# A routed expert layer in fp32: the 64-row part of the up-projection in pairs on row halves, its bias in the activation, and expert 0 up-projected for all tokens at once

### What is the reference?

```python
h = h + ffn(layernorm(h))            # h: 512 tokens x 192

def ffn(x, Ws, bs, W1, b1, W2, b2):  # 9 experts, hidden width 768
    route_prob = softmax(xt @ Ws + bs)
    p, routes = max(route_prob), argmax(route_prob)
    h = gelu(einsum('td,edf->tef', xt, W1) + b1)
    out = einsum('tef,efd->ted', h, W2) + b2
    common = out[:, 0, :]            # expert 0, for every token
    sel = out[token, routes[token]]
    return where(routes == 0, common, p * sel + (1 - p) * common)
```

### What was edited?

The 64 low features of the up-projection now lie on partitions 0 to 63 for even chunks and on 64 to 127 for odd ones, and the matmuls of an even and an odd chunk follow each other, each on its half of the array's rows and into another PSUM bank. The activations' low features are copied to both halves. The bias is no longer a row of the contraction; it is transposed once, early in the kernel, and added by ScalarE as the bias of the Gelu, which becomes six operations of 128 columns for a routed expert. Expert 0 is up-projected with all 512 tokens as the moving operand, two chunks at a time, with six Gelus of 512 columns. The logits are computed with tokens on the partitions directly, without the copy and the transpose. The order of TensorE's work around the routing is new as well. The low weights are loaded in two DMAs for each expert, with runs of 128 elements.

```diff
+        def l1_bank(j, f):
+            return 2 * ((j + 1) % 2) + f % 2
+
+        def l1_cols(f):
+            return slice(f // 2 * P, (f // 2 + 1) * P)
+
+        def low_rows(src):
+            return src.rearrange("k (g two m) -> two k g m", two=2, m=P)
...
+            sp.dma_start(b1r[:], w1b_d[:, KB]).then_inc(b1_loaded, 16)
             for e in range(NE):
-                sp.dma_start(w1[0:P, e, 0], w1a_d[e]).then_inc(expert_loaded[e], 16)
-                sp.dma_start(w1[0:KB + 1, e, 1], w1b_d[e]).then_inc(expert_loaded[e], 16)
+                sp.dma_start(w1a[:, e], w1a_d[e]).then_inc(expert_loaded[e], 16)
+                for half in range(2):
+                    sp.dma_start(w1b[half * KB:(half + 1) * KB, e],
+                                 low_rows(w1b_d[e, 0:KB])[half]).then_inc(expert_loaded[e], 16)
...
-            pool.wait_ge(mean_set, 1)
-            pool.memset(xr[KB:KB + 1, :, 1], 1.0).then_inc(ones_row_set, 1)
-            pool.wait_ge(ones_row_set, 1)
...
+            act.wait_ge(b1_turned, 1)
+            act.activation(b1[:], ps[:, 4, 0:NE * FC].rearrange("p (f e) -> p e f", e=NE), ACT.Copy).then_inc(b1_ready, 1)
...
+            for half in range(2):
+                act.wait_ge(u2T_ready[half], 2)
+                act.activation(uT[KB:P, 1, HALF[half]], uT[0:KB, 1, HALF[half]], ACT.Copy).then_inc(u2T_doubled, 1)
...
-            def hidden(s):
-
-                act.wait_ge(hidden_ready, s + 1)
-                if s >= 2:
-                    act.wait_ge(down_ready, s - 1)
-                act.activation(hT[:, s % 2].rearrange("p (g f) -> p g f", g=2), ps[:, l1_banks(s), 0:FH],
-                               ACT.Gelu).then_inc(gelu_ready, 1)
-
-            for s in range(STEPS):
-                hidden(s)
-                if s == 1:
+            def hidden0(f):
+
+                act.wait_ge(hidden0_ready, f // 2 + 1)
+                act.activation(hT0[:, f], ps[:, f % 4], ACT.Gelu, bias=b1[:, 0, f:f + 1]).then_inc(gelu0_ready, 1)
+
+            def hidden(j, bias):
+
+                act.wait_ge(hidden_ready, j + 1)
+                if j >= 2:
+                    act.wait_ge(down_ready, TILES + j - 1)
+                for f in range(FC):
+                    last = act.activation(hT[:, j % 2, f * P:(f + 1) * P], ps[:, l1_bank(j, f), l1_cols(f)], ACT.Gelu,
+                                          bias=bias[:, f:f + 1])
+                last.then_inc(gelu_ready, 1)
+
+            act.wait_ge(b1_ready, 1)
+            for f in range(FC):
+                hidden0(f)
+                if f == 3:
                     act.wait_ge(shares_turned, 1)
                     act.activation(coefT[:], ps[0:NE, 6], ACT.Copy).then_inc(coefT_ready, 1)
+            for j in range(NR):
+                hidden(j, b1[:, j + 1])
...
-            dve.wait_ge(logits_projected, 1)
-            dve.tensor_copy(part[:, 0:P], ps[:, 7, 0:P]).then_inc(logits_copied, 1)
             dve.wait_ge(logits_ready, 1)
-            logit_rows = ps[:, 6, 0:P].rearrange("p (t e) -> p t e", e=QW)[:, :, 0:NE]
+            logit_rows = ps[:, 7, 0:P].rearrange("p (t e) -> p t e", e=QW)[:, :, 0:NE]
             bsb = vec[:, V_BS:V_BS + NE].unsqueeze(1).to_broadcast([P, TILES, NE])
...
                 dve.tensor_copy(xr[:, j % 2, 0], ps[:, 6 + j % 2, 0:P]).then_inc(rowsT_ready, 1)
-                dve.tensor_copy(xr[0:KB, j % 2, 1], ps[0:KB, 6 + j % 2, P:2 * P]).then_inc(rowsT_ready, 1)
+                for half in range(2):
+                    dve.tensor_copy(xr[half * KB:(half + 1) * KB, j % 2, 1],
+                                    ps[0:KB, 6 + j % 2, P:2 * P]).then_inc(rowsT_ready, 1)
...
+            pe.wait_ge(consts_loaded, 16)
+            pe.wait_ge(b1_loaded, 16)
+            for f in range(FC):
+                last = pe.transpose(ps[:, 4, f * NE:(f + 1) * NE], b1r[:, f * P:(f + 1) * P], ident[0:NE, 0:NE])
+            last.then_inc(b1_turned, 1)
...
-            pe.wait_ge(consts_loaded, 16)
+            pe.wait_ge(b1_ready, 1)
...
-            for k, rows in enumerate((slice(0, P), slice(0, KB))):
-                for i in range(TILES):
-                    last = mm(ps[i * QW:(i + 1) * QW, 7, 0:P], ws[rows, k], uT[rows, k, i * P:(i + 1) * P],
-                              start=(k == 0), stop=(k == 1), skip_group_check=True, tile_position=(0, i * QW))
-            last.then_inc(logits_projected, 1)
+            for i in range(TILES):
+                for k, rows in enumerate((slice(0, P), slice(0, KB))):
+                    last = mm(ps[:, 7, i * QW:i * QW + NE], uT[rows, k, i * P:(i + 1) * P], ws[rows, k, 0:NE],
+                              start=(k == 0), stop=(k == 1))
+            last.then_inc(logits_ready, 1)
             def turn_rows(j):
                 pe.wait_ge(rows_gathered[j % NR], 16 * (j // NR + 1))
                 if j >= 2:
-                    pe.wait_ge(rowsT_ready, 2 * (j - 1))
+                    pe.wait_ge(rowsT_ready, 3 * (j - 1))
                 b = 6 + j % 2
                 pe.transpose(ps[:, b, 0:P], xg[:, j % NR, 0:P], ident)
                 pe.transpose(ps[0:KB, b, P:2 * P], xg[:, j % NR, P:D], ident).then_inc(rows_turned, 1)
-            def hidden(s):
-
-                if s >= TILES:
-                    pe.wait_ge(rowsT_ready, 2 * (s - TILES + 1))
-                    xa, xb = xr[:, s % 2, 0], xr[0:KB + 1, s % 2, 1]
-                else:
-                    xa, xb = uT[:, 0, s * P:(s + 1) * P], uT[0:KB + 1, 1, s * P:(s + 1) * P]
-                if s >= 2:
-                    pe.wait_ge(gelu_ready, s - 1)
-                pe.wait_ge(expert_loaded[expert(s)], 48)
-                w = w1[:, expert(s)]
+            def hidden0(g):
+
+                if g == 0:
+                    pe.wait_ge(expert_loaded[0], 64)
+                    pe.wait_ge(u2T_doubled, 2)
+                if g == 2:
+                    pe.wait_ge(gelu0_ready, 2)
+                for f in (2 * g, 2 * g + 1):
+                    mm(ps[:, f % 4], w1a[:, 0, f * P:(f + 1) * P], uT[:, 0], start=True, stop=False)
+                for half in range(2):
+                    r = slice(half * KB, (half + 1) * KB)
+                    last = mm(ps[:, (2 * g + half) % 4], w1b[r, 0, g], uT[r, 1], start=False, stop=True,
+                              tile_position=(half * KB, 0))
+                last.then_inc(hidden0_ready, 1)
+
+            def down0(i):
+
+                if i == 0:
+                    pe.wait_ge(gelu0_ready, FC)
+                if i >= 2:
+                    pe.wait_ge(result_ready, i - 1)
                 for f in range(FC):
-                    c = slice(f * P, (f + 1) * P)
-                    o = ps[:, 2 * (s % 2) + f // 3, f % 3 * P:(f % 3 + 1) * P]
-                    mm(o, w[:, 0, c], xa, start=True, stop=False)
-                    last = mm(o, w[0:KB + 1, 1, c], xb, start=False, stop=True)
-                last.then_inc(hidden_ready, 1)
-
-            def down(s):
-
-                pe.wait_ge(gelu_ready, s + 1)
-                if s >= 2:
-                    pe.wait_ge(result_ready, s - 1)
-                for f in range(FC):
-                    last = mm(ps[:, 4 + s % 2, 0:D], hT[:, s % 2, f * P:(f + 1) * P], w2[:, expert(s), f],
+                    last = mm(ps[:, 4 + i % 2, 0:D], hT0[:, f, i * P:(i + 1) * P], w2[:, 0, f],
                               start=(f == 0), stop=(f == FC - 1))
                 last.then_inc(down_ready, 1)
-            pe.wait_ge(ones_row_set, 2)
-            hidden(0)
-
-            pe.wait_ge(logits_copied, 1)
-            pe.transpose(ps[:, 6, 0:P], part[:, 0:P], ident).then_inc(logits_ready, 1)
-            hidden(1)
+            def hidden(j):
+
+                pe.wait_ge(rowsT_ready, 3 * (j + 1))
+                if j < 2:
+                    pe.wait_ge(gelu0_ready, 2 * j + 4)
+                else:
+                    pe.wait_ge(gelu_ready, j - 1)
+                if j < NR:
+                    pe.wait_ge(expert_loaded[j + 1], 64)
+                e = expert(j)
+                for f in range(FC):
+                    mm(ps[:, l1_bank(j, f), l1_cols(f)], w1a[:, e, f * P:(f + 1) * P], xr[:, j % 2, 0],
+                       start=(f < 2), stop=False, skip_group_check=True)
+                for f in range(FC):
+                    r = slice(f % 2 * KB, (f % 2 + 1) * KB)
+                    last = mm(ps[:, l1_bank(j, f), l1_cols(f)], w1b[r, e, f // 2], xr[r, j % 2, 1],
+                              start=False, stop=True, skip_group_check=True, tile_position=(f % 2 * KB, 0))
+                last.then_inc(hidden_ready, 1)
+
+            def down(j):
+
+                pe.wait_ge(gelu_ready, j + 1)
+                pe.wait_ge(result_ready, TILES + j - 1)
+                for f in range(FC):
+                    last = mm(ps[:, 4 + j % 2, 0:D], hT[:, j % 2, f * P:(f + 1) * P], w2[:, expert(j), f],
+                              start=(f == 0), stop=(f == FC - 1))
+                last.then_inc(down_ready, 1)
+
+            hidden0(0)
```

(75 more changed lines are left out.)

### What did one profiled run look like?

How to read it: one execution, slowest core, us unless ns; L and a number is a source line. 1 busy time by engine, 2 the same in 40 slices (tenths; PEclk the granted TensorE clock), 3 DMA queues, 4 the chain that set the end, 5 groups by cost and what they waited for, 6 DMA issues and landing times.

```text
span 155.9 us, 2349 instructions
## 1 busy us (share of the span) xinstructions
PE 136.1 (87%) x870; PEld 109.8 (70%) x870; DVE 78.7 (50%) x223; ACT 51.2 (33%) x94; POOL 51.2 (33%) x57
## 2 busy tenths in 40 slices
PE   6809939999799999867999899999989999999940
PEld 3207717885345456557993798998979999999930
DVE  0046999916974685899468168845110222221010
ACT  0327992001062699912435162201022032022200
POOL 2000789207000080894000000037727727231240
PEclk9965996999999999995599999999999999999995
DMA  4999999999999881000000300002482212010000
GB/s 110 374 417 409 395 231 323 339 321 309 311 312 298 249 238 41 0 0 0 4 0 0 101 0 6 0 0 71 86 252 51 57 32 52 25 38 6 3 28 16
DMA packets 8477, 21.47 MB, mean 138 GB/s; under 512 B 1385, under 2 KB 3360, under 8 KB 8464
## 3 DMA queue, kind: packets, MB, share of 16 engines
q1 hardware_dynamic: 6592, 16.96, 34.4%
q0 software_dynamic: 1152, 1.93, 5.6%
q10 hardware_dynamic: 720, 2.40, 4.2%
HBM read 19.75 MB, written 1.97 MB: 139 GB/s over the span
## 4 chain that ended last, share of the span: by engine, by line
PE 60%; DVE 16%; ACT 8%; DMA 8%; issue 4%; SPq 1%; POOL 0%; POOLq 0%; DVEq 0%
PE ps L1137 15%; PE ps L1127 11%; PE ps L1128 10%; DMA arena<-wtok_dram 8%; PE ps L952 5%; DVE arena L659 5%; PE ps L1007 4%; DVE arena L743 3%; PE ps L1082 3%; PE ps L930 2%; PE ps L993 2%; PE ps L1049 2%; PE ps L1041 2%; PE ps L1161 1%; ACT arena L523 1%
## 5 line engine op out<-in xcount | busy, mean ns | idle before, releaser
L1137 PE MATMUL ps<-w,arena 128*128 128x192 f32 x144 | 25.3, 327 | 0.0
L587 ACT ACTIVATE arena<-ps 128x768 f32<-128x768 f32 x12 | 9.6, 811 | 44.2 <-PE ps L1128 27.8
L1137 PEld LDWEIGHTS ps<-w,arena 128*128 128x128 f32 x144 | 23.1, 190 | 0.2 <-issue 0.2
L659 DVE SCALAR_TENSOR_TENSOR arena<-arena,vec 128x192 f32<-128x192 f32 x32 | 19.5, 653 | 4.6 <-ACT arena L482 4.2
L952 PE MATMUL ps<-arena 128*128 128x193 f32 x64 | 14.8, 389 | 6.9 <-DVE arena L659 6.9
L952 PEld LDWEIGHTS ps<-arena 128*128 128x128 f32 x64 | 12.7, 226 | 9.3 <-issue 6.5
L405 POOL DMA_INDIRECT arena<-expert_rows,tok_u x8 | 7.9, 983 | 33.9 <-DVE tok_w L880 31.8
L1127 PE MATMUL ps<-xr,w 128*128 128x128 f32 x96 | 18.6, 275 | 0.5 <-issue 0.5
L1128 PE MATMUL ps<-xr,w 65*128 65x128 f32 x96 | 18.7, 274 | 0.1
L960 PE MATMUL ps<-ones,mean 128*128 128x512 f32 x30 | 16.0, 682 | 2.2 <-POOL mean L347 1.3
L903 DVE SCALAR_TENSOR_TENSOR arena<-ps,arena 128x192 f32<-128x192 f32 x8 | 3.3, 418 | 28.8 <-PE ps L1137 19.8
(11 more groups left out here) (180 smaller groups left out, 212.4 us busy)
## 6 DMA issues: line engine op xcount, KB each, us to landing
w<-w_dram SPq DMA_DIRECT2D x9, 576.0 KB
arena<-wtok_dram SPq DMA_DIRECT2D x8, 480.0 KB, 13.2
w<-w1a_dram SPq DMA_DIRECT2D x9, 384.0 KB
arena<-xT_dram ACTq DMA_DIRECT2D x4, 512.0 KB, 8.7
w<-w1b_dram SPq DMA_DIRECT2D x9, 195.0 KB
win<-win_dram SPq DMA_DIRECT2D x1, 676.5 KB, 18.0
token_base<-h SPq DMA_DIRECT2D x1, 386.0 KB
expert_rows<-u SPq DMA_DIRECT2D x1, 384.0 KB, 2.6
```

The lines of the kernel that those rows point to most:

```text
L587: act.activation(hT[:, s % 2].rearrange("p (g f) -> p g f", g=2), ps[:, l1_banks(s), 0:FH], ACT.Gelu).then_inc(gelu_ready, 1)
L659: ins = dve.scalar_tensor_tensor(wc[:, t, 0:D], wtok[:, t, s], g, wc[:, t, 0:D], ALU.mult, ALU.add)
L1137: last = mm(ps[:, 4 + s % 2, 0:D], hT[:, s % 2, f * P:(f + 1) * P], w2[:, expert(s), f], start=(f == 0), stop=(f == FC - 1))
```

### How long did it take before?

| what | value |
| --- | --- |
| median of 3 runs | 158.07 us (157.75 to 158.12) |
| the profiled execution | 157.75 us, span in the trace 155.9 us |
| TensorE matmuls | 136.1 us busy, 87% of the span |
| VectorE | 78.7 us, 50% |
| ScalarE | 51.2 us, 33% |
| GpSimd | 51.2 us, 33% |
| down-projections (L1137), x144 | 25.3 us |
| up-projections on gathered rows (L1127 and L1128), x96 each | 18.6 and 18.7 us |
| up-projections of expert 0 (L1127 and L1128), x48 each | 9.6 and 9.3 us |
| granted TensorE clock, mean | 0.935 of full speed |

### What did the forecast say?

From the routed experts on, TensorE was taken to bound the kernel nearly without a gap. 158.1 - 5.4 (pairs) - 1.2 (earlier first routed expert) = 151.5 us, taken as 151.8 for small new waits, range 150.3 to 157.0.

### Did it help?

Slower: a run takes 2.5% more time than it did.

The changed kernel took 162.19 us (median of ten executions) where the kernel before took 158.10 us: a ratio of 1.025, 95% interval 1.023 to 1.027. It is slower. Two of its ten executions fell in a slower state of the chip (near 167.4 us) and are left out of the ratio; the other eight took 161.54 to 162.68 us.

What follows compares the result with a forecast made beforehand.

Steps and rivals of the forecast that it cites:

- the new form of the logits: Before the experts: without copy, transpose and up-projection in between, VectorE starts on the logits near 88.3 instead of 90.27 us.
- The six Gelus: Routed experts: an expert's six short Gelus have the 1.95 us of the down-projection before them to hide behind.
- The pairs: Routed up-projections: paired 64-row matmuls run together, 0.67 instead of 1.34 us for each of eight experts, 5.4 us in all.
- Expert 0's saving: Before the routed experts: expert 0 drops from 10.7 to 7.7 us of TensorE; first routed expert starts 1.2 us earlier.
- The rival that the prediction named: Up-projections: pairs do not run together, expert 0 takes 10.3 us and delays the gathers, about 159.4 us; slower had 0.13.
- The token numbers: Routing: their matmul, behind expert 0's first two down-projections, comes near 102.1 instead of 101.17 us, first gather near 104.8.

### Why was the prediction wrong?

The forecast was 151.8 us, faster by 4%; the changed kernel took 162.2 us where the one before took 158.1, slower by 2.5%. The runs named below, each the changed kernel with one or two things altered, were timed on another chip, where the changed kernel took 162.5 us and the kernel before 156.2 to 156.6.

**The main cause, which the prediction counted as a gain, is the new form of the logits.** It said that VectorE could start on them near 88.3 us instead of 90.27, since a copy, a transpose and an up-projection no longer stood in between. It started at 89.98. The prediction's 88.3 leaves 1.8 us for the sixteen logits instructions, 0.11 us each. They took 3.40 us, where the old column tiles took 0.78, and the granted clock fell to half (1.2 of 2.4 GHz) from 87.8 us to about 94.7, so that the first two chunks of expert 0 took 5.28 us instead of 2.79. With the old logits alone put back the clock stayed at full speed over this stretch, and the kernel took 159.0 us instead of 162.5, 3.5 of the some 6 us by which it was slower there than the kernel before. The stretch from the transposes ahead of the logits to the first routed expert was again 25.9 us, as before the change, against 30.3 us. The prediction read the price of a tiled and of an untiled matmul from the trace, and put the clock at full speed throughout without a reason.

**The six Gelus did not hide.** The prediction let them hide behind the 1.95 us of the down-projection before them. That holds in the steady steps, but the first routed down-projection has none before it. There the Gelus are released 4.0 us after the up-projection's end. In the kernel before, the release was 2.4 us late, and one Gelu of 0.81 us was over before TensorE came to its down-projection. In the changed kernel TensorE waits 2.2 us, and in one of two traces the clock fell behind the wait: a down-projection of 4.21 us, where steady ones take 1.95. With the old logits and one Gelu in place of six (0.82 instead of 1.67 us, bias left out) the kernel took 157.1 us, 1.9 us less than with the old logits and six, and 1.004 of the kernel before. The traces of the two account for 0.8 us of that.

**The pairs run together, but a step saves half of what was said.** The prediction had the 64-row part of the up-projection fall from 1.34 to 0.67 us for each expert, 5.4 us in all. Measured are 0.87 us for the six matmuls and 0.15 us more for the transposes behind them, 4.53 us a step instead of 4.85: 0.32 us, 2.6 us in all. What is missing lies at the changes between matmuls over 128 rows and over 64: the starts are 0.11 us apart within one shape and 0.20 us at either end of the paired part. The logits changed shape seven times, with starts 0.18 to 0.19 us apart there. With the 128-row ones first and one such change left, the sixteen instructions took 2.0 us instead of 3.4, a part of which is the clock. The Trainium skill, page "TensorEngine Tiling (Array Packing)", section Key Properties, says that changing the tiling mode drains the engine, and that different tiles can load weights and multiply in parallel. The traces agree with the second (0.87 us for what took 1.34), and show time lost at each change (0.20 us from start to start instead of 0.11), as the first would make it.

**Even those 2.6 us did not show in the time.** With the pairs undone in the routed experts the kernel took 162.7 us against 162.5. On a further chip, with the old logits and GpSimd's row gathers split in two rows, it took 161.4 us without pairs and 161.1 with them. Each is from four executions that spread over 1.9 to 2.3 us. In the first trace without pairs the step was 4.85 us, but the clock did not fall behind the wait, which gave 2.8 us back. Against a trace with pairs that kept its clock too (the changed kernel with the logits matmuls reordered), the routed experts to the end took 47.2 us without pairs and 45.2 with them: 2.0 us arrive, and 0.6 us of the first two experts go into the wait.

**Expert 0's saving was used up as well.** The forecast had 7.7 us for its up-projection. At full clock it takes 8.5, and with the half clock it took 10.9, against 10.7 before. The rest went into TensorE's waits: 1.3 us for the last two Gelus of expert 0, and 3.7 us from its last down-projection to the first routed expert, for the gathered rows and their three copies. This is also why with the old logits put back the stretch was no shorter than before.

**The rival that the prediction named did not happen.** It was that pairs would not run at once, 159.4 us. The time went above it by another way. The token numbers came late (107.33 us, where 102.1 was forecast and 101.17 stood before). Moving them ahead of the down-projections started the gathers 3.6 us earlier and gained nothing (163.0 us): the copies of the gathered rows were held back until 1.3 us after the last gather, and the clock fell twice more. What late gathers cost by themselves is therefore open.

What stays open is what holds the Gelus back. They start 1.4 us after the end of the last of GpSimd's eight row gathers. They started at once where the gathers were over or were cut to five. With half of the stores' traffic they were as late, and with all of it and five gathers they were not. But with the gathers split a row of seven stood later in the kernel, and there TensorE itself stood still in pieces for 3.0 us, mostly between matmuls for which the program has no wait. Which part of the chip holds TensorE and its signals back was not found. It is open too why the clock falls behind the wait in some executions and not in others, and which property of the new logits brings it down there.

### What carries over to other kernels?

Before a small product is rewritten to save a copy and a transpose, price it by its instructions and changes of shape, not by its moving columns: with nine of them an instruction still took 0.11 us, each with a load of 128 weight columns. Here the engine's clock fell behind them as well, for the large matmuls that followed. Matmuls on row halves do run at once, but each change of shape costs 0.07 to 0.09 us more than another matmul of the same shape; group them. And a wait that nothing stood behind is not free for a change: look in the trace of before for signals that come late and ask what the faster or reordered kernel will have standing there.

### What did the runs show of the hardware?

- Two fp32 matmuls over 64 rows, on different row halves and in different PSUM banks, run together: twelve instructions took 0.87 us, and 1.34 us on full rows; the two of a pair started 0.007 us apart.
- A release from TensorE to ScalarE can come 4.0 us late while GpSimd issues a row of eight indirect gathers: 4.0 us in six traces, 3.6 and 2.4 us in two others, 0.05 us where the gathers were over or cut to five. In one trace a release to VectorE came 2.3 us late instead, 1.3 us after the last gather. Beside a row of seven, TensorE stopped between matmuls that wait for nothing.
- After a wait of 2.2 to 2.5 us the granted clock fell to half in some executions (3.90 and 4.21 us for a down-projection of 1.95) and not in others (2.22 us behind 2.19 and behind 2.54 us of waiting), for one and the same kernel as well.
